# Second light bias added to the residual rows by Pool in the output projection's stage

### What is the reference?

```python
x = x + xattn(layernorm(x), ctx, mask, Wq, Wkv, Wo)      # x is "x1" in the kernel

def feedforward(x, gamma, w1, b1, w2, b2):
    h = rmsnorm(x, gamma)
    h = gelu(h @ w1.T + b1)
    return h @ w2.T + b2                                  # b2_l is the bias of this study

n = layernorm(x)
light = feedforward(n, gamma_l, w1_l, b1_l, w2_l, b2_l)
s = n @ routing_token
scores = coor_descent(s, 50, effective_k, 1.0)
_, selected = top_k(scores, 512)
heavy = feedforward(n[selected], gamma_h, w1_h, b1_h, w2_h, b2_h)
x = x + light + scatter(heavy, selected)
```

### What was edited?

The bias b2 is loaded in the output projection's stage, spread over all partitions, and Pool adds it to x1 there, tile by tile, once the chunk's z and routing sums have been made from x1. In the light branch the bias product, the matrix and the row that it used, their loads and their preparation are gone.

```diff
--- before
+++ after
@@ project_out
-def project_out(nc, x, attT, wo, rt, w1, w2, z_rows, scores, x1, light_w, consts):
+def project_out(nc, x, attT, wo, rt, w1, w2, b2, z_rows, scores, x1, light_w, consts):
...
-        rt_all = sb("rt", [P, D])
+        rt_all, b2_all = sb("rt", [P, D]), sb("b2", [P, D])
...
+        b2_loaded, b2_added = sem("b2_loaded"), sem("b2_added")
...
             load_o(3)
+            sp.dma_start(b2_all[:, :], b2.rearrange("(a d) -> a d", a=1).partition_broadcast(P)
+                         ).then_inc(b2_loaded, 16)
             sp.dma_start(w1_raw[:, :, :], rows_by_tile(w1, KT)).then_inc(w_loaded[1], 16)
...
+        @block.gpsimd
+        def _(pool):
+            pool.wait_ge(b2_loaded, 16)
+            for c in range(LCHUNKS):
+                pool.wait_ge(z_done, c + 1)
+                pool.wait_ge(along_done, (c + 1) * TILE)
+                for t in range(TILE):
+                    pool.tensor_tensor(x1[:, c, t, :], x1[:, c, t, :], b2_all[:, :], ALU.add).then_inc(b2_added, 1)
@@ light_and_route
-        pick, bias_row = sb("pick", [P, P], F32R), sb("bias_row", [P, D], F32R)
...
-            pool.memset(f32(pick[:, :]), 0.0).then_inc(pick_made, 1)
-            pool.memset(f32(bias_row[:, :]), 0.0).then_inc(bias_made, 1)
...
-            pool.memset(f32(pick[0:1, :]), 1.0).then_inc(pick_made, 1)
...
-            pool.memset(f32(pick[32:33, :]), 1.0).then_inc(pick_made, 1)
...
                 if c == BASES - 1:
-                    pool.wait_ge(bias_made, 4)
                     pool.wait_ge(row_out, 16)
...
-            for at in (0, 32):
-                sp.dma_start(row[at:at + 1, 0:D], b2.rearrange("(a d) -> a d", a=1)).then_inc(b2_loaded, 16)
...
-            act.wait_ge(b2_loaded, 32)
-            act.wait_ge(bias_made, 1)
-            act.activation(bias_row[0:1, :], row[0:1, 0:D], ACT.Copy).then_inc(bias_made, 1)
-            act.activation(bias_row[32:33, :], row[32:33, 0:D], ACT.Copy).then_inc(bias_made, 1)
...
-            dve.wait_ge(b2_loaded, 32)
-            dve.wait_ge(bias_made, 3)
-            dve.tensor_tensor(bias_row[32:33, :], row[32:33, 0:D], f32(bias_row[32:33, :]),
-                              ALU.subtract).then_inc(bias_made, 1)
...
                 products(pe, ps[:, YB + t, :],
-                         [(pick[:, :], bias_row[:, :])] +
                          [(gg[:, c % 2, m, t * P:(t + 1) * P], w[:, m, :])
...
-            pe.wait_ge(pick_made, 3)
-            pe.wait_ge(bias_made, 4)
```

More of the change, by code:

```diff
@@ L1044, in by_token, with light_and_route @@
     return bass.IndirectOffsetOnAxis(slot[:, s, 0:1].bitcast(I32), 0)
-def light_and_route(nc, z_rows, x1, out, scores, score_row, slots, light_w, gamma, b1, b2, gamma_h, b1_h,
+def light_and_route(nc, z_rows, x1, out, scores, score_row, slots, light_w, gamma, b1, gamma_h, b1_h,
                     w1_split, w2_split, weights, ranks, row, junk, slot, z, heavy_cols, w2_arrived, consts):
@@ L1071, in light_and_route @@
         TB, MB, YB = 0, 2, 4
-        small_loaded, b2_loaded, heavy_loaded = sem("small_loaded"), sem("b2_loaded"), sem("heavy_loaded")
-        pick_made, bias_made = sem("pick_made"), sem("bias_made")
+        small_loaded, heavy_loaded = sem("small_loaded"), sem("heavy_loaded")
         same_made, before_made, ids_ready = (sem(n) for n in ("same_made", "before_made", "ids_ready"))
@@ L1105, in _ @@
                                channel_multiplier=-1).then_inc(same_made, 1)
-            pool.memset(f32(pick[:, :]), 0.0).then_inc(pick_made, 1)
-            pool.memset(f32(bias_row[:, :]), 0.0).then_inc(bias_made, 1)
-            pool.wait_ge(bias_made, 1)
-            pool.wait_ge(pick_made, 1)
-            pool.memset(f32(pick[0:1, :]), 1.0).then_inc(pick_made, 1)
-            pool.wait_ge(pick_made, 2)
-            pool.memset(f32(pick[32:33, :]), 1.0).then_inc(pick_made, 1)
-            pool.wait_ge(pick_made, 3)
             pool.memset(before[:, :], 1.0).then_inc(before_made, 1)
@@ L1739, in xattn_ffn @@
         w2_arrived = ctx.enter_context(nc.semaphore("w2_arrived"))
-        project_out(nc, x, attT, wo, rt, w1_l, w2_l, z_rows, scores, x1, light_w, consts)
+        project_out(nc, x, attT, wo, rt, w1_l, w2_l, b2_l, z_rows, scores, x1, light_w, consts)
         w1_hi = ctx.enter_context(nc.sbuf_tensor("w1_hi", [P, KT, FH], F32R))
@@ L1757, in xattn_ffn @@
             ("heavy_gamma", KT), ("heavy_b1", MH))]
-        light_and_route(nc, z_rows, x1, out, scores, score_row, slots, light_w, gamma_l, b1_l, b2_l, gamma_h, b1_h,
+        light_and_route(nc, z_rows, x1, out, scores, score_row, slots, light_w, gamma_l, b1_l, gamma_h, b1_h,
                         w1_split, w2_split, weights, ranks, row, junk, slot, z, heavy_cols, w2_arrived, consts)
```

### What does the profiler show before the change?

The page is one execution under the profiler, slowest core; times in us unless marked ns, Lnnn a source line. Parts: engine busy times, 40 slices in busy tenths (PEclk is TensorE's granted clock), DMA queues, the critical chain, the costliest instruction groups (busy, mean ns, idle before and its releaser), DMA issues. The chain is left out here.

```text
span 2684.0 us, 43324 instructions
## 1 busy us (share of the span) xinstructions
PE 2487.8 (93%) x15584; PEld 2201.2 (82%) x15584; DVE 2010.8 (75%) x3843; ACT 1760.5 (66%) x3166; POOL 566.0 (21%) x691
## 2 busy tenths in 40 slices
PE   2699999999999999999999999999986788799998
PEld 2689989988998998899889889988975567688886
DVE  5589979978997997899799789978975686552222
ACT  3478958877885887788688778867874653111110
POOL 0013212321231132123113202321420012240110
PEclk7799999999999999999999999999998889899999
DMA  8402122130312323031322212232227556410100
GB/s 321 177 27 93 36 100 91 46 117 13 99 43 101 89 46 109 19 101 40 107 81 52 70 57 100 41 108 78 49 49 250 207 182 212 131 49 15 48 32 16
DMA packets 143464, 241.56 MB, mean 90 GB/s; under 512 B 33139, under 2 KB 69523, under 8 KB 138645
## 3 DMA queue, kind: packets, MB, share of 16 engines
q1 hardware_dynamic: 129268, 202.58, 24.1%
q0 software_dynamic: 9136, 21.55, 2.9%
q10 hardware_dynamic: 4848, 14.70, 1.4%
HBM read 177.77 MB, written 61.00 MB: 89 GB/s over the span
## 5 line engine op out<-in xcount | busy, mean ns | idle before, releaser
L633 DVE TENSOR_TENSOR b_ptlo<-b_ps,b_pthi 128x512 fp32r<-128x512 f32 x1024 | 657.9, 682 | 88.8 <-ACT b_pthi L566 76.6
L566 ACT ACTIVATE b_pthi<-b_ps 128x512 fp32r<-128x512 f32 x1024 | 595.8, 598 | 141.7 <-PE b_ps L730 113.3
L730 PE MATMUL b_ps<-ident,b_probs 128*128 128x128 f32 x4096 | 593.3, 273 | 5.7 <-DVE b_ptlo L633 4.3
L745 PE MATMUL b_ps<-b_pthi,b_vs 128*128 128x256 f32 x2048 | 586.2, 312 | 6.0 <-DVE b_ptlo L633 6.0
L555 ACT ACTIVATE b_probs<-b_probs,b_lowest 128x1024 f32<-128x1024 f32 x512 | 585.0, 1143 | 8.2 <-DVE b_lowest L620 8.0
L745 PE MATMUL b_ps<-b_ptlo,b_vs 128*128 128x256 f32 x2048 | 520.8, 280 | 0.0
L730 PEld LDWEIGHTS b_ps<-ident,b_probs 128*128 128x128 f32 x4096 | 473.5, 140 | 46.7 <-DVE b_ptlo L633 10.1
L745 PEld LDWEIGHTS b_ps<-b_pthi,b_vs 128*128 128x128 f32 x2048 | 386.1, 189 | 14.6 <-DVE b_ptlo L633 9.3
L745 PEld LDWEIGHTS b_ps<-b_ptlo,b_vs 128*128 128x128 f32 x2048 | 388.3, 190 | 5.2
L620 DVE CUSTOM_DVE_ANT_0 b_probs<-b_ps,b_mask_add,b_lowest 128x1024 f32<-128x1024 f32 x256 | 327.5, 1279 | 30.3 <-DVE b_lowest L620 28.1
L710 PE MATMUL b_ps<-b_ks,b_qhi 128*128 128x512 f32 x1024 | 329.8, 403 | 8.2 <-DVE b_lowest L620 8.2
(11 more groups left out here) (179 smaller groups left out, 3587.7 us busy)
## 6 DMA issues: line engine op xcount, KB each, us to landing
raw<-ctxT SPq DMA_DIRECT2D x18, 1024.0 KB, 5.6
b_mask_in<-mask SPq DMA_DIRECT2D x64, 256.0 KB, 3.7
b_raw<-ctxT SPq DMA_DIRECT2D x16, 1024.0 KB, 6.9
w_hi_heads<-w_split SPq DMA_DIRECT2D x8, 1536.0 KB, 8.6
w_lo_heads<-w_split SPq DMA_DIRECT2D x8, 1536.0 KB, 12.0
a_xin<-x SPq DMA_DIRECT2D x8, 1024.0 KB, 6.9
xnT<-a_xt ACTq DMA_DIRECT2D x8, 1024.0 KB, 4.2
b_raw<-xnT SPq DMA_DIRECT2D x8, 1024.0 KB, 6.6
```

The costliest lines, as they stand in the source:

```text
L566: act.activation(pthi[:, g % RING, :], ps[:, TB + g % TBANKS, :], ACT.Copy).then_inc(pt_hi, 1)
L633: dve.tensor_tensor(ptlo[:, g % RING, :], ps[:, TB + g % TBANKS, :], f32(pthi[:, g % RING, :]), ALU.subtract).then_inc(pt_lo, 1)
L730: last = pe.transpose(ps[:, TB + g % TBANKS, m * NB + nt * P:m * NB + (nt + 1) * P], probs[:, j % 2 * NT + nt, col:col + P], ident[:, :])
L745: last = pe.matmul(ps[:, OB, 0:NB], vs[:, 2 * d + m, j % HALF, :], pt[:, v % RING, m * NB:(m + 1) * NB], start=(d == 0 and m == 0 and pt i ...
```

### How fast was the old version?

| what | value |
|---|---|
| median of 3 runs | 2689.26 us (2688.52 to 2690.1) |
| the profiled execution's own time / its span | 2685.69 us / 2684.0 us |
| TensorE busy, whole span | 2487.8 us (93%) |
| VectorE / ScalarE / Pool busy, whole span | 2010.8 / 1760.5 / 566.0 us |
| stretch 2034 to 2129 (output projection): TensorE / VectorE / Pool busy | 88.81 / 70.58 / 0.00 us of 95.00 |
| light branch, first instructions | 2137.1 us from the span's start |
| bias products on TensorE, first and last start | 2169.3 and 2285.1 us, 32 of them |
| ScalarE's two copies of the bias row at the light branch's start | 0.63 us each |
| first TensorE work of the heavy branch | 2300.82 us |

### Did it help?

New time over old: 1.0045, so close to no change.

The changed kernel takes 2698.47 us (median, 2694.1 to 2703.09) against 2686.8 us (2683.9 to 2690.1) of the kernel before: 1.0045 times as long, 95% interval 1.003 to 1.006, or 11.7 us slower. The profiled execution took 2702.72 us, with a span of 2701.0 us.

A forecast was written before the change was run, and what follows sets the result against it. TensorE was taken to bound most of the span, but not where the change saves work; 3.4 us gained less 2 us lost, net 1.4 us gained, gave 2688.0 us, between 2682.5 and 2694.0, within 0.2% at 0.62.

The forecast's parts named there:

- VectorE has slack enough that TensorE goes on unhindered: In the output projection's chunks before the last, Pool's additions would not delay TensorE; no loss was counted there.
- the sum: The prediction's total over the kernel: 3.4 us gained, 2 us lost, net 1.4 us gained, some 0.05%.
- The strongest way to slower: Pool holds VectorE beyond its slack in every chunk, 1.3 us in each of eight, about 10 us, 2698 us; slower 0.20.
- The last chunk: At the output projection's end, VectorE's work meets two Pool operations and ends 1.5 us later; 2 us lost with Pool's 0.5.
- The 0.5 us: Pool's last four additions at the output projection's end make the light branch start 0.5 us later, with the hand-over.
- The gain: In the light branch, removing 32 bias products and the bias row's preparation saves 3.4 us, as most products are off the path.
- 2.1 us were expected: Light branch: about 0.5 us from the bias row's preparation, 1.6 us from products between third and fourth turns.
- 1.3 us behind the last of them: Light branch's end: the last four results have no wait for VectorE behind them, so their bias products save 1.3 us.

### Why was the prediction wrong?

**The main cause.** The kernel became 11.7 us slower because Pool's 32 additions of the bias and those steps of VectorE that read two tiles of SBUF take turns, and VectorE had too little slack in the output projection to bear it. Beside additions, VectorE's routing sum (four a chunk, 128x512) took 1.77 instead of 0.75 us, and its split of a 2048-column input into a high and a low part 3.36 instead of 2.29 us; the stage went from 114.5 to 131.0 us, against 4.0 us gained in the light branch. With the additions alone taken out the stage took 115.1 us. With the same additions moved to a moment at which VectorE mostly reads PSUM it took 119.2 us, and the kernel 1.0006 times its old time (0.9993 to 1.002). With the routing sum replaced by one that has a single SBUF input, and the additions left in place, it took 117.3 us. The page "SBUF — State Buffer" of the Trainium skill, section "Who interferes with whom", states that a VectorE instruction with two SBUF inputs contends with a GpSimd instruction that reads SBUF, and that one with at most one such input, outside VectorE's two-port modes, does not. By that, the traces of these steps agree: 1.77 us with two inputs, 0.74 us with one, 0.68 us with one operand in PSUM. One small step with a single SBUF input was held all the same (1.22 instead of 0.17 us); whether it ran in such a mode no run shows.

**The step that failed.** The prediction held that in the chunks before the last "VectorE has slack enough that TensorE goes on unhindered", and gave those chunks nothing. In the trace before, late chunks start 10.88 us apart, at TensorE's pace, and VectorE waits 1.96 us for TensorE in each: that is its slack, and 8.9 us are its own. In the changed kernel Pool held it 4.15 us a chunk, and 8.9 + 4.15 = 13.1 us is more than TensorE's 10.88: VectorE sets the pace, and the chunks start 13.0 us apart. With the additions started later the hold was 2.0 us a chunk, and with the one-input sum about 1.6 us, about the slack or less, and the chunks stayed at 10.8 us. Five chunks were held by the full 4.15 us in the changed kernel; before they had taken 9.24, 9.24, 10.23, 10.89 and 10.88 us (in the first two VectorE was late and had no wait for TensorE at all), so they grew by 14.6 us. The chunks ahead of and behind them grew by 1.9 us, and 3.5 us came back in the last one, where VectorE no longer waited for TensorE: 13.0 us, which the sum had put at nothing. A hold of 0.85 us on one VectorE step beside Pool (0.18 to 1.03 us in the light branch) was seen, used for the last chunk and dropped for the others, and the slack could be read in the same trace. The strongest way to slower named this mechanism, at 2698 us, and was not given enough weight. That its time was met is in part luck: it added 1.3 us in each of eight chunks, where five grew by 14.6 us together and part of that came back.

**Why the meeting is complete.** The additions of a chunk start when ScalarE has made the normalised rows, some 3 us after VectorE's shift column, the last of a chunk's small steps that ScalarE needs. When VectorE has to make four tiles of x1 without waiting (4 x 0.61 = 2.4 us) and the mean, it begins the routing sums at the same moment: 2106.05 us, with Pool's additions at 2106.34. Once VectorE runs late, the waits that had kept the two apart are gone, and every chunk from the second on meets four additions.

**The last chunk** was given 1.5 us of delay on VectorE, from two steps held by Pool, and 0.5 us for Pool's own additions at the end, 2 us in all; it took 3.65 us. The 0.5 us was right. The delay was sized too small: four steps were held, three routing sums by 1.0 us each and a step of 128x4 elements by 0.85 us, and VectorE ended some 3.15 us late.

**The gain** had the right size. The prediction held that only about one of a chunk's four bias products lay on the path, so that the whole would be worth 3.4 us and not the 10.2 us of 32 products. The light branch took 163.69 us before, 159.67 after, and 160.35 and 160.64 us with the additions taken out and with them started later, 3.0 to 4.0 us less. How the gain divides is not shown: 2.1 us were expected at the branch's start and between the turns (TensorE's transposing) of the normalised rows, and 1.3 us behind the last of them; up to the start of the last turn these three kernels gained 2.8, 3.5 and 3.1 us, behind it 1.2 us and twice nothing (within 0.2 us). TensorE's wait for VectorE grew where a product ahead of it went away, from 2.41 to 2.62 us in one chunk.

### What carries over to other kernels?

Before work is given to an idle engine, ask what its operations hold up while they run, not only whether the engine is free: here 32 additions of 1.3 us on an idle Pool cost the stage 16 us, because they met two-input steps of an engine with only 2 us of slack in a chunk of 10.9 us. Work out that slack chunk by chunk, from the waits of the neighbour, and set it against the hold that a trace already shows in some other stage. If the work has to go there, start it from an event after which the neighbour reads PSUM or a single SBUF tile (a small step with a single tile was held here all the same); one wait took back 12 of the 16.5 us.

### What did the runs show of the hardware?

The two engines alternate: beside a train of additions each routing sum took 1.77 us and the sums began 1.71 us apart, against 0.68 us alone, and Pool's four additions took 6.72 us against 4.92. Who waits depends on the order: beside the split of 2048 columns, VectorE was held for 1.07 us in the changed kernel, and with the one-input sum, where the split came first, Pool's addition took 3.33 us instead of 1.29.

A tiny VectorE step can be held too. In the same variant, the step of 128x4 elements with one SBUF input and no accumulator took 1.22 us where it had taken 0.17 us: it ended at 2102.82 us, with Pool's last addition (2095.69 + 7.11 = 2102.80). The sum with one SBUF input and an accumulator was not held. What tells these two apart was not tried.
